# Eight slots in place of six for the expert pairs of a fused audio layer on one core

### Which function is being tuned?

```python
def _L0_ffn_ref(x, router_w, router_b, fc1_w, fc1_b, fc2_w, fc2_b):
    logits = jnp.einsum('btd,ed->bte', x, router_w) + router_b
    topk_val, topk_idx = jax.lax.top_k(logits, 2)
    weights = jax.nn.softmax(topk_val, axis=-1)
    onehot = jax.nn.one_hot(topk_idx, n_experts, dtype=x.dtype)
    cw = jnp.einsum('btk,btke->bte', weights, onehot)
    h = jnp.einsum('btd,efd->btef', x, fc1_w) + fc1_b
    h1, h2 = jnp.split(h, 2, axis=-1)
    a = _silu(h1) * h2
    y = jnp.einsum('bteh,edh->bted', a, fc2_w) + fc2_b
    return jnp.einsum('bted,bte->btd', y, cw)
h = _L0_tok_ref(x, L0_tok_W, L0_tok_b)
h = h + _L0_attn_ref(_layernorm(h), ...)
h = h + _L0_ffn_ref(_layernorm(h), ...)
```

### What does the change do?

The ring of slots for gathered rows (`xj`) and for scaled results (`yj`) goes from six to eight, each slot with its own pair of semaphores. The unrolled round is as long as the ring, so it goes from six pairs to eight: before, six pairs, twelve loop rounds of six and four pairs; after, eight pairs, nine loop rounds of eight and two pairs. The list of pairs, their order and the work of each stay the same, and the two rings still fit into the buffers that they borrow.

```diff
@@ -30,7 +30,7 @@
 SPARE = JOBS - -(-2 * NTOK // 128)
 XROW = D + 2
 PAIRS = JOBS // 2
-RING = 6
+RING = 8
 FULL = PAIRS // RING
 OVER = PAIRS - FULL * RING
@@ -177,8 +177,8 @@
-            xj_loaded0 xj_loaded1 xj_loaded2 xj_loaded3 xj_loaded4 xj_loaded5 xj_transposed xjT_ready fc1a_done fc1b_done gate_ready act_ready
-            fc1_picked fc2_picked fc2_done yb_ready yj_ready turned yj_sent0 yj_sent1 yj_sent2 yj_sent3 yj_sent4 yj_sent5
+            xj_loaded0 xj_loaded1 xj_loaded2 xj_loaded3 xj_loaded4 xj_loaded5 xj_loaded6 xj_loaded7 xj_transposed xjT_ready fc1a_done fc1b_done gate_ready act_ready
+            fc1_picked fc2_picked fc2_done yb_ready yj_ready turned yj_sent0 yj_sent1 yj_sent2 yj_sent3 yj_sent4 yj_sent5 yj_sent6 yj_sent7
```

### Where does the old version spend its time?

The page is one execution under the profiler, slowest core; times in us unless marked ns, Lnnn a source line. Parts: engine busy times, 40 slices in busy tenths (PEclk is TensorE's granted clock), DMA queues, the critical chain, the costliest instruction groups (busy, mean ns, idle before and its releaser), DMA issues.

```text
span 890.0 us, 17618 instructions
## 1 busy us (share of the span) xinstructions
PE 663.9 (75%) x4715; PEld 571.2 (64%) x4715; DVE 629.0 (71%) x2210; ACT 410.5 (46%) x982; POOL 554.4 (62%) x645
## 2 busy tenths in 40 slices
PE   2676988877887888788877733588999999999500
PEld 1454766765776666666755532488989989989500
DVE  4458788888888888888986446266777676776465
ACT  1343465545655565457554421244555554545300
POOL 3012336778777877777778877176777777777600
PEclk9989999999999999999999855699999999999855
DMA  3500001101111111110000102222232322222299
GB/s 86 174 18 18 2 18 42 36 27 36 44 36 32 30 45 37 41 42 27 23 15 25 33 30 71 69 79 76 80 83 83 83 80 82 83 78 82 70 366 318
DMA packets 75956, 60.09 MB, mean 68 GB/s; under 512 B 11605, under 2 KB 69490, under 8 KB 75922
## 3 DMA queue, kind: packets, MB, share of 16 engines
q1 hardware_dynamic: 52786, 33.40, 13.4%
q0 software_dynamic: 12416, 21.20, 7.5%
q10 hardware_dynamic: 10720, 5.11, 2.0%
HBM read 32.31 MB, written 27.28 MB: 67 GB/s over the span
## 4 chain that ended last, share of the span: by engine, by line
POOL 43%; issue 24%; DVE 15%; DMA 7%; PE 6%; ACT 1%; SPq 1%; POOLq 1%; ACTq 0%; DVEq 0%
POOL xrows L416 17%; POOL yrows L493 14%; DVE src L740 3%; DVE stats L723 3%; POOL turns L491 3%; DMA out<-srcT 2%; POOL rstd L404 2%; POOL hkeep L444 2%; POOL rstd_h L404 2%; DMA yrows<-n3x,hidT 2%; DMA hidT<-xrows 1%; DVE mv L728 1%; DVE hkeep L880 1%; DMA fc1T<-yrows 1%; PE psC L1286 1%
## 5 line engine op out<-in xcount | busy, mean ns | idle before, releaser
L416 POOL DMA_INDIRECT xrows<-n3x,slot_i x160 | 183.3, 1145 | 49.1 <-issue 49.1
L493 POOL DMA_INDIRECT yrows<-n3x,hidT x164 | 163.2, 995 | 37.8 <-issue 25.6
L1004 DVE COPY fc_now<-fc1T 128x512 f32 x164 | 64.2, 433 | 52.0 <-issue 51.8
L670 ACT ACTIVATE n3x<-attn,hidT 128x128 f32<-128x128 f32 x164 | 56.9, 394 | 90.3 <-DVE attn L987 90.3
L515 ACT ACTIVATE n<-r,shift,rstd 128x128 f32<-128x128 f32 x160 | 64.8, 481 | 58.4 <-DVE shift L735 58.4
L1275 PE MATMUL psA<-km,fc_now 128*128 128x128 f32 x656 | 88.1, 278 | 0.0
L1067 PE MATMUL psC<-x1T,w 128*128 128x320 f32 x256 | 87.5, 447 | 0.4
L1275 PE MATMUL psB<-km,fc_now 128*128 128x128 f32 x656 | 87.5, 277 | 0.0
L1076 PE MATMUL psC<-w,hidT 128*128 128x128 f32 x640 | 87.3, 297 | 0.0
L1286 PE MATMUL psC<-tail,srcT 128*128 128x128 f32 x656 | 86.8, 275 | 0.0
L1076 PEld LDWEIGHTS psC<-w,hidT 128*128 128x128 f32 x640 | 82.9, 211 | 4.2 <-issue 4.2
(11 more groups left out here) (206 smaller groups left out, 1393.3 us busy)
## 6 DMA issues: line engine op xcount, KB each, us to landing
hidT<-xrows SPq DMA_DIRECT2D x164, 65.0 KB, 1.9
xin<-in_x SPq DMA_DIRECT2D x16, 375.0 KB
hidT<-yrows SPq DMA_DIRECT2D x8, 640.0 KB, 7.8
fc1T<-yrows SPq DMA_DIRECT2D x8, 640.0 KB, 8.1
yrows<-n3x,hidT POOLq DMA_INDIRECT x164, 2.3
xrows<-n3x,slot_i POOLq DMA_INDIRECT x160, 2.5
out<-src ACTq DMA_DIRECT2D x8, 256.0 KB, 7.2
out<-srcT ACTq DMA_DIRECT2D x8, 256.0 KB, 7.5
```

Source lines behind the costliest of these rows:

```text
L416: pool.indirect_dma_start(xrows[:, :], bass.IndirectOffsetOnAxis(slot_i[0:n, par, k, t:t + 1], 0), n3x[0:n, par, k, t, :], None, compute_o ...
L493: pool.indirect_dma_start(yrows[:, :], bass.IndirectOffsetOnAxis(xj[:, r, v, D + 1:].bitcast(i32), 0), yj[:, r, v, :], None, compute_op=AL ...
L670: last = nc.scalar.activation(yj[:, r, v, :], y_b[:, 1 - q, v, :], ACT.Copy, scale=xj[:, r, v, D:D + 1])
L1004: last = nc.vector.tensor_copy(fc1_now[:, q, v, :], fc1T[:, bass.ds(e * (2 * HID), 2 * HID)])
```

### What were the times without the change?

| what | value |
|---|---|
| time, median of 3 runs | 893.14 us (891.53 to 893.62) |
| the profiled execution | 891.96 us, span 890.0 us |
| TensorE busy | 663.9 us (75%) |
| VectorE busy | 629.0 us (71%) |
| GpSimd busy | 554.4 us (62%) |
| ScalarE busy | 410.5 us (46%) |
| mean granted TensorE clock | 0.91 |

### What was predicted before the run?

The prediction took TensorE's expert stage to be bound by the six slots' round trip; 24 us plus about 3 us saved, 4 us left for GpSimd and jitter, gave 893.1 - 23 = 870 us, 80% range 864 to 883.

### Faster or slower?

Change in run time: -2.8%.

The kernel with eight slots takes 868.86 us (median; 866.5 to 869.65) where the kernel before takes 893.38 us (891.53 to 894.3): ratio 0.9724, 95% interval 0.9698 to 0.9749, so 24.5 us or 2.8% less. The profiled execution took 868.19 us, with a span of 866.4 us.

What follows compares the result with a forecast made beforehand.

Steps and rivals of the forecast that it cites:

- The cause: Expert stage: TensorE, held up by six slots awaiting landed stores, takes 3.24 us a step; eight slots should allow 2.90 us.
- The length of a slot's trip: Expert stage: a slot's round trip of about 6 x 3.24 = 19.4 us is the limit; eight slots allow 23.2 us.
- The sum: Whole kernel: 24 us plus about 3 us saved in the expert stage, 4 us left out, 893.1 - 23 = 870 us.
- The 27 us: Expert stage: 24 us saved over 70 steps from 600.7 to 828.0 us, about 3 us on late steps before.
- the 4 us kept back: Expert stage: 4 us of the expected saving left for GpSimd's pace, its losses at loop turns and jitter.
- the start: Before the expert stage, which begins at about 567 us: this part was to keep its length.
- The end: After the expert stage: the last store's landing and the final sums were to keep their lengths.
- The next limit: Expert stage: GpSimd, which starts the stores, at 2.74 us a pair without waiting, 0.16 us under TensorE.
- The other side: Expert stage loop turns: fresh 3 us at each of nine, pace unchanged at 3.24 us, about 899 us; chance of slower 0.03.

### Why was the prediction right?

The prediction was 870 us with a range of 864 to 883; the kernel takes 868.86 us. Point by point:

**The cause: the number of slots, and nothing else in the change.** The prediction said that TensorE should set the pace of the expert stage and was held up by the ring of six slots for gathered rows, because a slot is loaded again only when its previous pair's scattered store has landed. It is so. With six slots a step takes 3.24 us, with eight 2.90 us, and over the 81 steps the stage falls from 260.9 to 232.7 us, 28.1 us less. With six slots and a longer unrolled round (twelve pairs) the kernel takes 897.7 us beside 895.2 us of the kernel before, 3.26 us a step; the length of the round gains nothing. With seven slots it takes 867.2 us, as with eight. With eight slots for the gathered rows and only four for the results it takes 868.6 us, so the gain lies in the gathered rows' slots alone.

**The length of a slot's trip.** The prediction took it from 6 x 3.24 = 19.4 us. That product alone is only the time between two uses of a slot, which any cause of slow steps would lengthen; that there is no slack in it has to be seen elsewhere. The chain of waits of the kernel before shows one such trip's end. TensorE had started the transposes of the pair that held the slot at 627.96 us, and then (start us, us):

```profile
642.38 2.23 DMA yrows<-n3x,hidT
...
645.30 1.83 DMA hidT<-xrows
647.13 0.05 issue
647.17 0.44 PE psC L1261 x2
647.61 0.89 PE psC L1286 x8
```

From one pair's transposes to those of the next in the same slot, 647.17 - 627.96 = 19.2 us: 14.4 us until the second scatter starts, 2.2 us until it has landed, 0.7 us in the sync engine's queue, 1.8 us for the gather. With eight slots the first part is shorter: the transposes of one pair start at 665.23 us and its second scatter at 678.45 us, 13.2 us later; with the other parts as before the slot would be ready again after about 18.0 us (an estimate from these rows). Seven steps of 2.90 us are 20.3 us, so seven slots are enough with 2.3 us to spare, and eight have 5.2 us. The chain also shows why a late gather does more than delay its own pair: the transposes stand ahead of fc2 of the pair three before in TensorE's order (L1261 at 647.17 us, L1286 at 647.61 us), so the wait lengthens the trips of the pairs under way. That this feedback makes up the 1.2 us between the two trips is argued from the order, not measured.

The Trainium skill, "DMA: Bandwidth & Descriptors", section "Anatomy of one DMA — SWDGE (gpsimd) path", gives a DMA started by GpSimd a nearly constant part of about 2.0 us, beside the time for its bytes, and puts most of it down to the receipt of the write. The traces agree on the size: the scatter takes 2.3 us to land (median; 2.2 at the least) in the kernels with six and with eight slots alike, though the DMA traffic rose from 82 to 91 GB/s. None of these runs tells what that time consists of.

**The sum.** The prediction counted 24 us for 70 steps at 2.90 us, 3 us for the steps before 600 us, and kept back 4 us for jitter and for GpSimd. The 27 us were nearly right (28.1 measured); the 4 us kept back were not needed, since after the first steps TensorE never waits. What made the sum come out is the start, which the prediction let keep its length: in the profiled executions the expert stage begins 4.6 us later with eight slots (571.61 after 567.05 us), although the first stage has the same code. So the total hit the mark partly by luck: in these two profiles two errors of about 4 us cancelled. The end kept its length as predicted (62.05 after 62.06 us). I can't tell the reason for the late start. The profiles of the experiments began that stage at 569.6 us (seven slots), 570.5 us (four slots for results), 571.5 us (half of fc2) and 572.5 us (six slots, longer round), so it does not go with the number of slots, and the times of the kernel with six slots alone range from 892.2 to 900.0 us in 13 executions; there is one profile of each kernel, which is too few to say more.

**The next limit.** The prediction put GpSimd at 2.74 us a pair, just under TensorE's 2.90, and kept back part of its 4 us for it. In the change itself GpSimd took nothing: with eight slots it still waited 9.6 us for ScalarE between 590 and 790 us (26.8 us with six). With half of fc2 left out (one run), which takes 0.45 us a step off TensorE, the step falls to about 2.7 us and not to 2.45, and GpSimd no longer waits for anyone; so it is the next limit. A ring deeper than seven slots can't help here for a nearer reason: TensorE is busy all the time at its own 2.90 us.

**The other side.** Longer unrolled bodies were to cost 3 us at each turn of the loop. They cost nothing that shows: with eight slots 78 steps in a row average 2.90 us, loop turns included. The kernel with six slots and a round of twelve came out 0.3% slower than the kernel before (interval 0.05 to 0.5%), far from such a price, and its expert stage is as long as with a round of six (260.5 and 260.9 us from the first to the last pair's transposes).

### What carries over to other kernels?

Read a ring's depth from the trace, as the slot's whole trip divided by the step of the engine that should set the pace: here 18.0 to 19.4 us by 2.90 us, 6.2 to 6.7, so seven slots. One fewer cost every engine 0.34 us at every step, which is more than the trip without waits would say (18.0 / 6 = 3.00 us against 3.24 measured); one more brought nothing. Count the trip from one use of the slot to the next: it goes on after the last computation, here with the landing of a store whose addresses lie in the slot, the queue's own time and the next load. When two engines' steps are as close as 2.90 and 2.72 us, work out beforehand how much of a gain the second one lets through.

### What did the runs show of the hardware that was not expected?

With the gathers ahead, each of the 160 transposing matmuls between 575 and 815 us took 272 to 273 ns (272 to 333 ns in the kernel before), and TensorE sat idle before none of them, though the sync engine's queue still waited 88.7 us for scattered stores to land in that time.

GpSimd's add on a single element, which only keeps its turns in order, has no fixed length: between 590 and 790 us its median is 368 ns in the kernel before, where GpSimd waited 26.8 us for ScalarE ahead of it, 240 ns with eight slots (9.6 us), and 181 ns with half of fc2 left out (no wait). So in these three kernels its median is shorter the less GpSimd waits before it; why, these runs don't tell.
